# Expert scatters without a mutual wait, meta columns kept one block longer, and VectorE's small scan-stage operations in three groups

**Profiler page.** One profiled execution on the slowest core, in us unless ns is written; L12 is line 12 of the kernel. 1 busy time (PEld: TensorE's weight loads), 2 busy tenths in 40 slices (PEclk: granted clock), 3 DMA queues, 4 the chain that ended last, 5 costly groups with the idle time before them and its releaser, 6 DMA issues. The chain is left out here.

```text
span 1988.4 us, 24368 instructions
## 1 busy us (share of the span) xinstructions
PE 1591.9 (80%) x6945; PEld 988.9 (50%) x6946; DVE 1301.1 (65%) x2057; ACT 945.8 (48%) x1795; POOL 895.9 (45%) x416
## 2 busy tenths in 40 slices
PE   4286687888897888877888858869999999999980
PEld 2021223534533534524525414758877888887770
DVE  3088999899899899999899999222222222222226
ACT  2477665567565567665576543212222222222223
POOL 0385876586585586686586672111011111011114
PEclk9699897797897797997897878879999999999995
DMA  4552643353353353353353340764444444444437
GB/s 131 123 153 50 153 117 86 91 133 86 91 133 82 95 131 72 106 132 87 80 133 86 99 113 6 236 201 144 156 158 158 150 149 154 156 157 158 158 111 256
DMA packets 136951, 252.14 MB, mean 127 GB/s; under 512 B 15313, under 2 KB 68418, under 8 KB 136754
## 3 DMA queue, kind: packets, MB, share of 16 engines
q1 hardware_dynamic: 130402, 233.49, 42.3%
q0 software_dynamic: 6480, 17.83, 2.4%
HBM read 205.76 MB, written 45.51 MB: 126 GB/s over the span
## 5 line engine op out<-in xcount | busy, mean ns | idle before, releaser
L463 POOL TENSOR_TENSOR big<-big,B 128x2048 f32<-128x2048 f32 x128 | 579.8, 4535 | 223.4 <-PE psA L1453 187.8
L880 ACT ACTIVATE psH<-big,A_q 128x512 f32<-128x512 f32 x512 | 352.4, 691 | 210.1 <-DVE big L1029 200.5
L1020 DVE TENSOR_TENSOR_SCAN psH<-psH,big 128x512 f32<-128x512 f32 x256 | 311.3, 1217 | 80.4 <-POOL big L463 42.5
L1029 DVE TENSOR_TENSOR big<-psH,C 128x512 f32<-128x512 f32 x512 | 342.6, 669 | 0.0
L1020 DVE TENSOR_TENSOR_SCAN psH<-psH,carry,big 128x512 f32<-128x512 f32 x256 | 326.3, 1274 | 17.6 <-ACT psH L880 17.5
L504 POOL DMA_INDIRECT con_dram<-eo,dest x71 | 67.9, 956 | 565.8 <-ACT eo L932 556.7
L1453 PE MATMUL psA<-big,gsum 128*32 128x512 f32 x1024 | 243.5, 698 | 70.1 <-DVE big L1029 69.6
L1521 PE MATMUL psP<-big,hT 128*128 x1136 | 266.3, 388 | 35.5 <-issue 33.6
L1510 PE MATMUL psH<-nTb,ew_s 128*128 128x128 f32 x2272 | 272.4, 279 | 1.1 <-DMA ew_s<-in_L_ffn_ew_dram 0.2
L1510 PEld LDWEIGHTS psH<-nTb,ew_s 128*128 128x128 f32 x2272 | 262.2, 193 | 19.5 <-issue 18.4
L1521 PEld LDWEIGHTS psP<-big,hT 128*128 128x128 f32 x1136 | 212.0, 192 | 77.9 <-issue 51.4
(11 more groups left out here) (164 smaller groups left out, 1667.0 us busy)
## 6 DMA issues: line engine op xcount, KB each, us to landing
ew_s<-in_L_ffn_ew_dram SPq DMA_DIRECT2D x71, 1024.0 KB, 5.1
big<-ud_dram SPq DMA_DIRECT2D x128, 512.0 KB, 8.3
ud_dram<-ud SPq DMA_DIRECT2D x32, 512.0 KB, 2.7
xb<-rows_dram SPq DMA_DIRECT2D x71, 130.0 KB
B<-bc_dram SPq DMA_DIRECT2D x128, 64.0 KB, 2.3
C<-bc_dram SPq DMA_DIRECT2D x128, 64.0 KB, 2.2
big<-in_L_ffn_ew_dram SPq DMA_DIRECT2D x8, 1024.0 KB
big<-con_dram SPq DMA_DIRECT2D x16, 512.0 KB, 8.8
```

What stands on the lines that cost most here:

```text
L463: nc.gpsimd.tensor_tensor(X[:, Q % NX], rep[:, g % 2, 1], B4[:, f:f + 1, :].broadcast_to([P, NR, TC]), ALU.mult).then_inc(bx_ready, 1)
L880: nc.scalar.activation(psH[:, r, :], rep[:, g % 2, 0, r, :], ACT.Exp, scale=A_q[:, c, r, f:f + 1]).then_inc(dA_ready, 1)
L1020: nc.vector.tensor_tensor_scan(psH[:, r, :], psH[:, r, :], X[:, Q % NX, r, :], start, ALU.mult, ALU.add).then_inc(scan_done, 1)
L1029: nc.vector.tensor_tensor(X[:, Q % NX, r, :], psH[:, r, :], C4[:, f, :], ALU.mult).then_inc(hc_ready, 1)
```

**Starting point.**

| | before |
|---|---|
| median time | 1965.81 us (1964.98 to 1972.96) |
| profiled execution: time, span | 1990.18 us, 1988.4 us |
| TensorE busy | 1591.9 us (80%) |
| VectorE busy | 1301.1 us (65%) |
| ScalarE busy | 945.8 us (48%) |
| GpSimd busy | 895.9 us (45%) |
| 440 to 1080 us | scan stage |
| 1410 to 1930 us | expert stage, granted TensorE clock 1.00 from 1410 to 1900 |

**Reference program.**

```python
def _L0_ffn_ref(hidden_states, norm_weight, router_w, sw1, sb1, sw2, sb2, ew1, eb1, ew2, eb2):
    D, H, O, E, TOPK = (256, 1024, 256, 8, 2)
    ...
    normed = hidden_states * jax.lax.rsqrt(var + 1e-08) * norm_weight
    shared = jnp.maximum(normed @ sw1 + sb1, 0.0) @ sw2 + sb2
    probs = jax.nn.sigmoid(flat @ router_w.T)
    scores, idx = jax.lax.top_k(probs, TOPK)
    w = scores / (jnp.sum(scores, axis=-1, keepdims=True) + 1e-06)
    comb = comb.at[jnp.arange(T)[:, None], idx].add(w)
    h = jnp.maximum(jnp.einsum('td,edh->teh', flat, ew1) + eb1[None, :, :], 0.0)
    eo = jnp.einsum('teh,eho->teo', h, ew2) + eb2[None, :, :]
    routed = jnp.einsum('teo,te->to', eo, comb)
    return shared + routed.reshape(b, s, -1)
```

**Change tried.** Each row of the expert stage's meta columns is first copied into a buffer of its own (`hold_meta`), where `meta` works on it one block later, after the bias of the next block; the load of rows waits for the copy. Scatters wait no longer for each other; only the buffers' earlier use is waited for, on VectorE. Rows that carry no token get destination 0 or 1 by the parity of the block (the real ones begin at 2). In the scan stage the small operations of one chunk keep their order, but stand in three groups, at steps (8, 0), (11, 0) and (14, 0).

```diff
-    CON = T + 1
+    CON = T + 2
...
-        wt = sb("wt", [P, 2, 3])
+        mt = sb("mt", [P, 2, 4])
+        wt = sb("wt", [P, 2, 4])
...
-            nc.gpsimd.iota(tok[:], pattern=[[P, NSUB]], base=1, channel_multiplier=1,
+            nc.gpsimd.iota(tok[:], pattern=[[P, NSUB]], base=2, channel_multiplier=1,
...
-            def hand_out(i, par, turn):
-
-                after(pool, eo_out[1 - par], (turn + par) * 16)
+            def hand_out(i, par):
+
                 pool.wait_ge(eo_ready, i + 1)
                 settled(pool)
                 nc.gpsimd.indirect_dma_start(
...
-                    rows = con_dram[1 + j * CON + k * TC:1 + j * CON + (k + 1) * TC, :]
+                    rows = con_dram[2 + j * CON + k * TC:2 + j * CON + (k + 1) * TC, :]
...
-                         (4, 2): [(moments, -1)], (4, 3): [(variances, -1)], (7, 3): [(inverses, -1)],
-                         (8, 0): [(biases, -1)], (10, 3): [(prob_one, -1)], (11, 0): [(prob_inverse, -1)],
-                         (11, 1): [(equal, -1)], (11, 2): [(greater, -1)], (11, 3): [(ties, -1)],
-                         (12, 0): [(beaten, -1)], (12, 1): [(ranks, -1)], (12, 2): [(chosen, -1)], (12, 3): [(tops, -1)],
-                         (13, 3): [(pick_all, -1)], (14, 0): [(sums, -1)],
-                         (14, 1): [(add_rows, -1, 0, 0), (slot_rows, -1)], (14, 2): [(add_rows, -1, 0, 1), (score_sum, -1)],
-                         (14, 3): [(score_eps, -1)], (15, 0): [(score_inverse, -1)], (15, 1): [(weights, -1)],
-                         (15, 2): [(experts, -1)]}
+                         (4, 2): [(moments, -1)], (4, 3): [(variances, -1)],
+                         (8, 0): [(inverses, -1), (biases, -1)],
+                         (11, 0): [(part, -1) for part in (prob_one, prob_inverse, equal, greater, ties, beaten, ranks,
+                                                           chosen, tops)],
+                         (14, 0): [(part, -1) for part in (pick_all, sums, slot_rows, score_sum, score_eps, score_inverse,
+                                                           weights, experts)],
+                         (14, 1): [(add_rows, -1, 0, 0)], (14, 2): [(add_rows, -1, 0, 1)]}
...
+            def hold_meta(i, par, turn):
+
+                dve.wait_ge(xb_here[par], turn * 16 + 16)
+                if not isinstance(i, int) or i >= 2:
+                    dve.wait_ge(m_link, i * 2 - 2)
+                nc.vector.tensor_copy(mt[:, par, :], xb[:, par, D:D + 4]).then_inc(meta_done, 1)
+
             def meta(i, par, turn):
 
                 e = dve.value_load(block_exp[0:1, ds(i, 1)], min_val=0, max_val=E - 1)
-                dve.wait_ge(xb_here[par], turn * 16 + 16)
+                dve.wait_ge(meta_done, i + 1)
                 after(dve, eo_out[par], turn * 16)
-                nc.vector.tensor_tensor(wt[:, par, 0:1], xb[:, par, D + 3:D + 4], exp_no[:, ds(e, 1)], ALU.not_equal)
-                nc.vector.tensor_tensor(wt[:, par, 1:2], xb[:, par, D + 1:D + 2], xb[:, par, D:D + 1],
-                                        ALU.subtract).then_inc(m_link, 1)
-                dve.wait_ge(m_link, i + 1)
+                nc.vector.tensor_tensor(wt[:, par, 0:1], mt[:, par, 3:4], exp_no[:, ds(e, 1)], ALU.not_equal)
+                nc.vector.tensor_tensor(wt[:, par, 1:2], mt[:, par, 1:2], mt[:, par, 0:1], ALU.subtract)
+                nc.vector.tensor_scalar(wt[:, par, 3:4], mt[:, par, 2:3], float(par), None, ALU.max).then_inc(m_link, 1)
+                dve.wait_ge(m_link, i * 2 + 1)
                 nc.vector.scalar_tensor_tensor(out=wt[:, par, 2:3], in0=wt[:, par, 0:1], scalar=wt[:, par, 1:2],
-                                               in1=xb[:, par, D:D + 1], op0=ALU.mult, op1=ALU.add)
+                                               in1=mt[:, par, 0:1], op0=ALU.mult, op1=ALU.add)
                 nc.vector.scalar_tensor_tensor(out=dest[:, par, :], in0=wt[:, par, 0:1], scalar=float(CON),
-                                               in1=xb[:, par, D + 2:D + 3], op0=ALU.mult,
-                                               op1=ALU.add).then_inc(meta_done, 1)
+                                               in1=wt[:, par, 3:4], op0=ALU.mult, op1=ALU.add).then_inc(m_link, 1)
...
-            meta(0, 0, 0)
+            hold_meta(0, 0, 0)
             add_b1(0, 0)
             def one_pass(t):
                 for par in range(2):
                     add_b1(t * 2 + (par + 1), 1 - par)
-                    meta(t * 2 + (par + 1), 1 - par, t + par)
+                    hold_meta(t * 2 + (par + 1), 1 - par, t + par)
+                    meta(t * 2 + par, par, t)
                     add_b2(t * 2 + par, par, t)
```

More of the change, by code:

```diff
@@ L509, in one_pass @@
                 for par in range(2):
-                    hand_out(t * 2 + par, par, t)
+                    hand_out(t * 2 + par, par)
             one_pass(0)
@@ L514, in _ @@
                 one_pass(t)
-            hand_out(NBLK - 1, 0, NBLK // 2)
+            hand_out(NBLK - 1, 0)
             for k in range(NT):
@@ L1278, in _ @@
             add_b1(NBLK - 2, 1)
-            meta(NBLK - 2, 1, NBLK // 2 - 1)
+            hold_meta(NBLK - 2, 1, NBLK // 2 - 1)
+            meta(NBLK - 3, 0, NBLK // 2 - 1)
             add_b2(NBLK - 3, 0, NBLK // 2 - 1)
             add_b1(NBLK - 1, 0)
+            hold_meta(NBLK - 1, 0, NBLK // 2)
+            meta(NBLK - 2, 1, NBLK // 2 - 1)
+            add_b2(NBLK - 2, 1, NBLK // 2 - 1)
             meta(NBLK - 1, 0, NBLK // 2)
-            add_b2(NBLK - 2, 1, NBLK // 2 - 1)
             add_b2(NBLK - 1, 0, NBLK // 2)
```

**After the run.** The kernel now needs 6.0% less time.

| | before | after |
|---|---|---|
| median time | 1969.38 us (1964.98 to 1974.99, 4 runs) | 1849.84 us (1841.15 to 1861.17, 4 runs) |
| ratio, 95% interval | | 0.9395 (0.9333 to 0.9457) |
| profiled execution: time, span | 1990.18 us, 1988.4 us | 1853.4 us, 1851.6 us |
| read-back of the shared experts' rows, end of the scan stage | at 1325.5 us | at 1271.6 us |
| first addition of the expert results | at 1948.4 us | at 1811.7 us |

The change makes the kernel 119.5 us faster. Of the 137 us between the two profiled executions 54 us are gained up to the end of the scan stage and 83 us in the expert stage. The last matmul of the last down product starts 13.3 us ahead of the first addition before (1935.1 to 1948.4 us) and 13.6 us after (1798.1 to 1811.7 us): the drain gains nothing.

A forecast was written before the change was run, and what follows sets the result against it. It took TensorE's 8.08 us a block to bound the expert stage, and VectorE as busiest in the scan stage. Sum: 1965.8 - 24 - 2 - 10 = 1930 us; predicted 1932 us, 1906 to 1953 in 8 of 10 cases.

The forecast's parts named there:

- VectorE waits for a scatter in every block, and the scatter isn't what fills the time: Expert stage: VectorE waits 196.1 us over 47 blocks, but TensorE is busy for nearly all of each 8.46 us block.
- What is left is TensorE's own 8.08 us: Expert stage: a block falls from 8.46 to 8.08 us, 27 us over 70 blocks, of which 24 were taken.
- The change releases rows and weights sooner: Expert stage: both loads are released right after the bias addition, some microseconds sooner, so TensorE no longer waits for them.
- The drain gains 2 us: End of the expert stage: the last blocks drain without scatters waiting for each other, 2 us gained.
- Later places spare the waits for ScalarE, some 24 us: Scan stage: groups one step later no longer wait for ScalarE, 14.6 us over four blocks, some 24 over seven.
- 14 links exposed, 12 us: Scan stage: about 14 links per block become exposed, 0.1 to 0.15 us each, a loss of 12 us in all.
- The net of the two terms: Scan stage: spared waits for ScalarE, some 24 us, against exposed links, 12 us; net put at 10 us gained.
- The inflated operations I leave as they are: Scan stage: inflated operations, 2.1 us in L1105 for 256 elements, were given no gain in the sum.
- The way to slower that was named: Scan stage: GpSimd's long operation inflates a whole group of 17, about 8 us per block, 64 in all, ending at 2004 us.

**Why the prediction was right in direction and far too small.**

Main cause, expert stage. In the kernel before, one event, the end of a scatter, let the meta operations run, and these set off two things: by way of the rows' load and SyncE's order the 1 MB load of the next weights, and by way of second bias and weighing the next scatter. They were issued within about 0.1 us of each other, and the scatter took 5.5 us. That closed a ring of 8.34 us a block, 5.25 us of scatter and 3.09 us of everything else. With the weights issued earlier the scatter takes 2.9 us, the ring falls to about 6.0 us, below TensorE's 7.25 us, and TensorE sets the pace. Two things show it. The kernel before with the weights' load ahead of the rows' load on SyncE, and all waits for scatters kept, took 1898.7 us against 1967.5 us; its scatters took 2.4 us, and its expert stage 545 us against 623 us before and 540 us after the change. And in the kernel before itself, the first scatter with no load beside it, at the end of the stage, took 3.12 us in place of 5.5, and the next scatter followed 6.09 us after its start. The waits named in the change matter only through this: the changed kernel with each block's meta operations put back behind the previous scatter took 1848.5 us, the same as the 1849.8 us without. What is not separated is whether a short scatter with the weights still late would have given the whole gain.

Second cause, scan stage. The grouping alone took the kernel before from 1969.7 to 1930.5 us, the expert part alone to 1893.2 us; 39.2 + 76.6 = 115.8 us of 119.5 us. The cause is small VectorE operations that meet a GpSimd operation and wait for its end: in seven chunks they took 118.7 us spread out and 85.7 us in groups.

Point by point:

- "VectorE waits for a scatter in every block, and the scatter isn't what fills the time": the wait was read rightly, its weight wrongly. The chain of waits ran through the scatters and never through TensorE; it should have been summed (5.25 + 3.09 = 8.34 us against a pace of 8.46 us a block), and would have shown a closed ring.
- "What is left is TensorE's own 8.08 us" is the step that failed in the expert stage. The starts of two row transposes, with no named wait between them, stood 8.08 us apart, and this was taken for TensorE's floor. From the start of the transposes to that of the down product it held 0.95 us, 0.44 us of transposes and 0.51 us of "issue"; after the change the down product starts 0.22 us behind the transposes. The up product takes 3.57 us from its start to the next one in both, and the block 7.25 us in all. 1.2 us a block were there to be had (8.46 - 7.25), not 0.38: 83 us between the profiled executions and 77 us by the medians of the expert part alone, not 24. That the gap vanished because TensorE's sequencer, no longer held at a late wait, works ahead of the matmuls is argued only.
- "The change releases rows and weights sooner": right, and of the two the weights count: with only their load put ahead of the rows' load, the rows as late as before, the kernel before took 1898.7 us. What the prediction missed is that the weights' load lay on the scatter.
- "The drain gains 2 us": 13.3 us before and 13.6 us after between the start of the last matmul and the first addition. It gained nothing.
- "Later places spare the waits for ScalarE, some 24 us": that step failed. The waits of the small operations did go, from 17.7 to 3.0 us in seven chunks, but the scans then waited longer for ScalarE, 34.3 us in place of 25.4, and VectorE's idle time fell by 4 us. With the operations one quarter of a step later but not grouped the kernel took 1982.7 us against 1969.7 before.
- "14 links exposed, 12 us": right in size for one link, too much in all. An operation between scans overlaps the next one by some 0.07 us in the record (an addition of 0.40 us from 771.36 us, the scan behind it at 771.69), and a dependent one in a group starts some 0.03 us after the one ahead of it (764.23 + 0.17 to 764.44), which makes 0.1 us a link; over seven chunks the groups lost 4.6 us of such overlap. The net of the two terms was put at 10 us, though 24 - 12 is 12.
- "The inflated operations I leave as they are" is the term that was missing: 33.0 us in seven chunks. Additions, comparisons and casts that meet a GpSimd operation wait for its end: a cast of 8 elements a partition began at 803.02 us and ended at 806.52 us, GpSimd's product at 806.49 us. With that product cut from 4.5 us to pieces of 1.3 us the longest addition in the ranking fell from 4174 to 1123 ns. In a group one or two operations are caught, and the others pass while GpSimd is idle or waits. Less work on VectorE isn't time gained by itself: with the product in pieces the small operations also took some 30 us less, but VectorE's waits took 19 us more, and the kernel gained 7.5 us, where the groups gained 39.
- The way to slower that was named, that a group is caught as a whole, did not come about, for that reason.

The Trainium skill, "SBUF — State Buffer", section "SBUF: two separate sides", describes VectorE and GpSimd as sharing one pair of ports as an exclusive lock held for a whole instruction, by VectorE operations in a 2-port mode or, against a GpSimd operation that reads SBUF, with two SBUF inputs. The traces agree: products, additions, comparisons and casts on SBUF were caught (up to 4.2 us before and 4.5 us in the groups), a reduction of 256 elements never was (398 to 420 ns before), and the scans and products on PSUM were not either. The Trainium skill, "DMA: Bandwidth & Descriptors", section "Queues, rings and completion order", says that each DMA engine takes turns between the queues for which it has work, packet by packet. The scatter's 5.5 us when issued with a weights' load and 2.4 us when issued between two of them fit that; no run here looked into the packets.

**What to carry to other kernels.**

When the chain of waits runs through one transfer in every iteration, add the ring up and compare it with the pace before taking the busiest engine's recorded time for a floor: here TensorE, following a ring, showed "issue" gaps of 0.5 us, and they were gone when the ring was short. Then ask what else the same event sets off: here exchanging the order of two loads on SyncE, a few changed lines, gave 68.8 us, where the whole expert part gave 76.6. Small VectorE operations on SBUF beside GpSimd operations of 4.5 us were better kept together, so that one or two of them paid for all; that was worth 39 us here.

**What was not expected of the hardware.**

- A scatter of 128 rows of 256 fp32 values took 5.5 us to landing when issued together with a 1 MB load, 2.9 us when issued 2.2 to 2.5 us behind it, 3.1 us with no load beside it at the end of the stage, and 2.4 us when issued between two loads (5.4 us behind one, 1.8 us ahead of the next).
- A VectorE operation on as few as 4 or 8 elements a partition takes up to 4.5 us when it meets a GpSimd product of 128x2048, and pieces of 1.3 us on GpSimd shorten this to 1.5 us or less for most lines, 2.35 us where it waited for two of them; still, some 30 us less of recorded work on VectorE gave the kernel 7.5 us only.
- TensorE's block of 50 matmul records (32, 2 and 16) fell from 8.46 to 7.25 us with the same instructions in it and the granted clock at 1.00 in both (the higher of the two levels).
